# Down-projection groups spread over every cycle of an attention loop

**Profile.** The page is one execution under the profiler, slowest core; times in us unless marked ns, Lnnn a source line. Parts: engine busy times, 40 slices in busy tenths (PEclk is TensorE's granted clock), DMA queues, the critical chain, the costliest instruction groups (busy, mean ns, idle before and its releaser), DMA issues.

```text
span 1769.4 us, 36635 instructions; the slowest of 8 cores (1747.9 to 1769.4 us)
## 1 busy us (share of the span) xinstructions
PE 1565.8 (88%) x13404; PEld 605.4 (34%) x13404; DVE 801.4 (45%) x1032; ACT 1354.3 (77%) x1568; POOL 233.4 (13%) x342
## 2 busy tenths in 40 slices
PE   3876789996677789799999999999999999999988
PEld 1333344542122224233334333334333334333333
DVE  4416778873887848723222332323323223232333
ACT  2435568844699896799996899986999976999920
POOL 1110111121002000211110011110111110121111
PEclk9987899998799999899999899999999999999989
DMA  9953555489658413511110111110111210421037
GB/s 178 235 195 114 172 165 193 155 226 294 223 160 250 165 43 120 161 54 61 55 61 25 31 54 56 61 55 1 55 58 52 61 55 14 119 78 67 26 113 250
DMA packets 57236, 199.57 MB, mean 113 GB/s; under 512 B 8164, under 2 KB 14308, under 8 KB 55272
## 3 DMA queue, kind: packets, MB, share of 16 engines
q1 hardware_dynamic: 28360, 111.24, 20.7%
q0 software_dynamic: 28704, 86.00, 16.5%
HBM read 152.12 MB, written 45.09 MB: 111 GB/s over the span
## 4 chain that ended last, share of the span: by engine, by line
ACT 41%; PE 28%; issue 11%; DMA 8%; DVE 8%; SPq 1%; ACTq 1%; DVEq 0%; POOL 0%; POOLq 0%
ACT PTW L794 39%; PE pw L1344 12%; PE pw L1208 4%; PE pw L1184 3%; DMA twb<-wupT 2%; PE pw L1196 2%; DMA hb<-wdnT 2%; DMA q_sc<-kst 2%; PE pt L1166 2%; DVE asum L920 1%; PE pw L1381 1%; PE pw L1279 1%; DVE stat L865 1%; PE pw L1258 1%; DVE cacc L907 1%
## 5 line engine op out<-in xcount | busy, mean ns | idle before, releaser
L794 ACT ACTIVATE PTW<-pw 128x1024 bf16<-128x1024 f32 x1024 | 978.5, 1022 | 59.5 <-PE pw L1260 54.3
L1258 PE MATMUL pw<-qT,ktg 64*128 64x512 bf16 x1024 | 393.6, 388 | 56.5 <-ACT PTW L794 54.3
L1260 PE MATMUL pw<-qT,ktg 64*128 64x512 bf16 x1024 | 396.5, 390 | 0.0
L1279 PE MATMUL pw<-PTW,vg 128*32 128x512 bf16 x4096 | 321.6, 391 | 7.7 <-DVE rd L1039 7.7
L1344 PE MATMUL pw<-xf,wup 128*128 128x512 bf16 x1024 | 222.3, 379 | 2.1 <-ACT hT L802 2.1
L1258 PEld LDWEIGHTS pw<-qT,ktg 64*128 64x128 bf16 x1024 | 94.3, 93 | 371.5 <-issue 339.5
L1362 PE MATMUL pw<-wdn_b,hT 64*128 64x512 bf16 x1600 | 220.0, 376 | 0.0
L1288 PE MATMUL pw<-PTW,ones_bf 128*32 128x512 bf16 x2048 | 202.9, 386 | 0.0
L619 POOL DMA_DIRECT2D recs<-rd x128 | 64.8, 512 | 640.1 <-DVE rd L1041 638.3
L1344 PEld LDWEIGHTS pw<-xf,wup 128*128 128x128 fp8e4 x1024 | 99.6, 98 | 124.6 <-issue 5.6
L802 ACT ACTIVATE hT<-pw 128x512 bf16<-128x512 f32 x128 | 76.0, 597 | 84.7 <-PE pw L1344 84.7
(11 more groups left out here) (131 smaller groups left out, 1554.5 us busy)
## 6 DMA issues: line engine op xcount, KB each, us to landing
xbuf<-x_rot SPq DMA_DIRECT2D x14, 2048.0 KB, 11.1
twb<-wdnT SPq DMA_DIRECT2D x28, 512.0 KB, 3.9
twb<-wupT SPq DMA_DIRECT2D x27, 512.0 KB, 8.7
hb<-wupT SPq DMA_DIRECT2D x24, 512.0 KB, 5.1
kt_sc<-kst POOLq DMA_DIRECT2D x16, 512.0 KB, 9.0
vp_sc<-vst POOLq DMA_DIRECT2D x16, 512.0 KB, 6.8
hb<-wdnT SPq DMA_DIRECT2D x16, 512.0 KB, 18.8
recs<-rd POOLq DMA_DIRECT2D x128, 64.0 KB, 1.9
```

The costliest lines, as they stand in the source:

```text
L794: s.activation(PTW[n % NPT][:, :], pW[n % 2][:, :], AF.Exp, bias=0.0, scale=SCALE).then_inc(a_e, 1)
L1258: t.matmul(pW[n % 2][:, 0:QTS], ktg[0:64, kc * 128:(kc + 1) * 128], qT[g % 2][0:64, col:col + QTS], start=True, stop=True)
L1260: t.matmul(pW[n % 2][:, 512:512 + QTS], ktg[64:128, kc * 128:(kc + 1) * 128], qT[g % 2][64:128, col:col + QTS], start=True, stop=True).the ...
L1279: ins = t.matmul(pNum[quad * 32:quad * 32 + 32, 0:QTS], vg[:, kc * 128 + quad * 32:kc * 128 + quad * 32 + 32], PTW[n % NPT][:, hd * 512:hd ...
```

**Timings so far.**

- time, median of 3 runs (lowest, highest): 1766.85 us (1766.23, 1767.26)
- profiled execution: time, span of its slowest core: 1771.14 us, 1769.4 us
- spans of the 8 cores: 1747.9 to 1769.4 us
- PE busy: 1565.8 us (88%)
- ACT busy: 1354.3 us (77%)
- DVE busy: 801.4 us (45%)
- exponentials (L794): busy; idle ahead of them: 978.5 us, 59.5 us (54.3 us until PE's scores)
- down matmuls (L1362): first, last start: 737.5 us, 1693.8 us

**Task.**

```python
xn = _layernorm(x)
# attention: 16 heads of 64; keys and values from xn after a depthwise
# convolution with stride 2 (8192 -> 4096 rows)
att = softmax(einsum('bhnd,bhmd->bhnm', q, k) * scale)
attn = einsum('bhnm,bhmd->bhnd', att, v) @ out_w.T + out_b
# feed-forward with ternary weights, rms-normalised input of each linear
h = gelu(ternary_linear(xn, w_up))        # 1024 -> 4096
ffn = ternary_linear(h, w_down)           # 4096 -> 1024
x = x + attn + ffn
```

**Patch.** Each stretch of `DNC` is still cut into eight groups of the same cycles (the last stretch ends at 512 in place of 513). A group's 32 down steps are spread over all of its cycles, where the last cycle of a group had none; the next group's first steps come in the very next cycle. VectorE's two additions are taken up in the cycle that holds the last steps, not the cycle after. `out_cycle`, which keeps `block_out` away from the ends of groups, uses the moved ends.

```diff
 UPC = (109, 212, 312, 412)
-DNC = ((116, 212), (216, 312), (316, 412), (416, 513))
+DNC = ((116, 212), (216, 312), (316, 412), (416, 512))
...
     for lo, hi in DNG:
-        n = hi - lo - 1
+        n = hi - lo
         done += 32 * min(max(c + 1 - lo, 0), n) // n
     return done
...
-            for i in dn_groups(c - 1):
+            for i in dn_groups(c):
                 down_out(i)
```

**Predicted.** The prediction took ScalarE as the bound, 23.3 us a group, TensorE at 23.4 with the wait. Starvation of 0.15 us x 31 boundaries added 4.7 us, the row-scale spreads cancelling the spreading's gain: 1771.5 us, range 1766 to 1779.

**Effect.** The edit cost 0.78% of the run time.

The changed kernel is slower: 1779.82 us (median of 6 runs, 1774.77 to 1787.52) against 1766.54 us, a ratio of 1.0078 with a 95% interval of 1.0048 to 1.0108. The profiled execution took 1787.52 us, its slowest core 1786.0 us. Numbers of one core are of the slowest core of each profile (core 5 in both of these), where no other core is named. Of the 16.6 us by which core 5's span grew, 6.7 lie ahead of its first exponential (424.2 us in place of 417.5), in the front stage, which the change leaves alone; from 100 to 200 us its granted clock was 0.74, and 0.84 before.

The account below looks back on a forecast made before the run.

Parts of the forecast that it names:

- ScalarE sets the pace, 0.969 us an exponential: Where the down groups run: ScalarE's 32 exponentials take 31.01 us, 1.94 us a cycle of two, TensorE almost as full at 1.95.
- Spreading by itself gains almost nothing, 2 us at most: Down steps over all twelve cycles: TensorE needs 22.5 us against ScalarE's 23.3, already nearly gapless; gain 2 us at most.
- The wait is about 0.8 us, 0.9 with the weight load: At a group start: first down step waits for VectorE's second addition, 0.8 us, 0.9 with a weight load that can't be prefetched.
- ScalarE starves for 0.1 to 0.3 us; 0.15 x 31 boundaries: At group starts: scores behind the waiting step are one exponential ahead, so ScalarE idles; estimate 0.15 us x 31, 4.7 us.
- the lead of the scores: At group starts: TensorE's lead of one exponential; in the not-slower case it swallows the 0.8 us wait, leaving 1767 us.
- The row-scale spreads take up the gain: The two row-scale spreads, which stood in an idle cycle, use up the gain from spreading, 2 us at most.

**Why the prediction was wrong.**

The prediction had the direction (slower) and the wait that causes it, but its 1771.5 us was too little: 1779.8 us were measured, 13.3 us slower in place of 4.7, just over the range's end of 1779, with three of the six runs below it.

The main cause of the slowdown is the wait at the start of each group (32 down steps into two accumulator banks, then VectorE's two additions out of them). With the idle cycle gone, the first down step of a group needs the banks while VectorE is still adding the group before. TensorE mostly stands 0.74 us for it, 26 times, 20.2 us in all on the slowest core, and its cycle grows from 1.76 to 2.65 us. Putting the first steps behind the value matmuls of their cycle, with all else as changed, took these waits away at all but one boundary and brought the kernel to 0.9998 of the time of the kernel before (1770.06 us, against 1771.09 beside it).

**"ScalarE sets the pace, 0.969 us an exponential": this step failed.** The 0.969 us was about half of TensorE's cycle of 1.95 us, which ScalarE followed. The kernel before itself had the row that says so, from a stretch without down steps:
```profile
601.04 1.94 ACT L794 ACTIVATE PTW<-pw 128x1024 bf16<-128x1024 f32 x2 [3.82 <-PE pw L1260]
```
Two exponentials take 1.94 us and one by itself 1.02, so the second starts 0.92 us behind the first: 22.1 us for 24, well under the 23.2 us that a group took in the kernel before. With the additions cut to 64 of 512 columns, so that no first step waits for them, and the moved division put back, the same 24 exponentials took 22.67 us and the kernel 0.9908 of the time before. The same cut in the kernel before, where the idle cycle hides the additions, left it at 0.9991.

**"Spreading by itself gains almost nothing, 2 us at most": failed with it.** TensorE was the bound in the cycles with three steps, and in the idle cycle it had too little to do and waited for ScalarE. The kernel before, in the idle cycle that begins at 804.89 and behind it:
```profile
805.58 0.37 PE L1258 MATMUL pw<-qT,ktg 64*128 64x512 bf16 x1 [0.29 <-ACT PTW L794]
...
806.66 0.39 PE L1258 MATMUL pw<-qT,ktg 64*128 64x512 bf16 x1
...
808.61 0.39 PE L1258 MATMUL pw<-qT,ktg 64*128 64x512 bf16 x1
```
The idle cycle took 1.77 us, and the cycle of two steps behind it 1.95, where 1.76 do without a wait. Spread over all cycles, a group went from 23.2 to 22.67 us once the wait was gone, 0.5 us each, some 16 us for the kernel. The change thus has two large terms: about 0.5 us a group won, about 0.9 lost. Over 28 boundaries the loss is some 24 us, so an estimate of the sum is 8 us; the changed kernel with the division put back was 0.47% slower, 8.3 us. Of the 13.3 us this leaves 5; the moved division's 2.3, told below, are in them, and the rest lies within the interval of the measured ratio.

**"The wait is about 0.8 us, 0.9 with the weight load": held.** 0.74 us are recorded as the wait, and 23.54 - 22.67 = 0.87 us is what it adds to a group. That the difference is the weight load is not shown.

**"ScalarE starves for 0.1 to 0.3 us; 0.15 x 31 boundaries": the mis-sized term.** ScalarE's idle time at a boundary was 0.54 us, and a group grew by 0.3 to 0.4 us net of the gain, 9.1 us over the 24 ordinary groups that follow one. The 0.15 came out of a small difference: 22.5 + 0.9 = 23.4 us for TensorE against 23.3 for ScalarE. Its first term took a step off 1.95 us as 1.73 for a cycle of two, which measured 1.77, so that the twelve cycles take 22.7 and 23.5 with the wait; and the group of before, which the 23.3 stand for, was 23.2. The prediction also let the lead of the scores swallow most of the wait, but a wait of the engine that is the bound goes into the period. The 31 boundaries were 28, as the first group of a stretch follows none directly.

**What the prediction left out.** Moving the ends of groups moved the divisions of the attention sums, because the schedule keeps the two apart by a rule. At two boundaries a division of some 5 us of VectorE's time then stood ahead of the additions; the two groups grew by 3.1 us together, and putting the division back made them 1.8 and 0.5 us shorter, as long as the others. Behind a stand of 4.11 us on core 6 the granted clock fell to 1.2 GHz too.

**"The row-scale spreads take up the gain" (of 2 us at most): near for the spreads, wrong for the gain.** The two groups with a spread of the row scales ahead of them grew by 2.2 us together, but the gain that this was to take up was some 16 us. On core 1 TensorE stood 0.95 us there for the additions and then 0.69 for VectorE's copy of the spread, a wait that the kernel before has too. Its granted clock was 0.51 in the stretch after, where six down matmuls took 1.49 us in place of 0.81; before, no core shows the lower clock there.
```profile
1145.68 0.38 PE L1313 MATMUL pw<-dg,ones_bsq 128*128 128x128 bf16 x4 [0.95 <-DVE twb L1110]
...
1147.07 0.61 PE L1362 MATMUL pw<-wdn_a,hT 64*128 64x512 bf16 x4 [0.69 <-DVE bcf L1070]
...
1149.57 1.49 PE L1362 MATMUL pw<-wdn_a,hT 64*128 64x512 bf16 x6
```
```profile
1148.00:1151.40 3.40, 3.40 (x22) 0.76 (x14) 1.81 (x6) 2.05 (x2) 0.00 (x0) 0.51 0.00 0
```

**What to carry to other kernels.**

When two engines both look full, compare each one's pace with its own pace where the other has nothing extra to do: the one that speeds up there is the follower. An idle slot that hides a drain of the accumulators can be given up only if the next user of the banks comes after the drain; moving that user behind other work of its cycle turned the loss of 0.8% into 0.2% gained, once the division was put back too. And when a schedule is derived by rules from one another's times, list what else a moved time moves.

**What the runs showed of the hardware.**

ScalarE's rows hide free time. Its exponentials last 1.02 us each while they can follow one another at 0.92, so at TensorE's 0.97 us a piece they still overlap and leave no gap: ScalarE shows 99% busy (39.76 of 40 us) and could still go 5% faster.
```profile
800.00:840.00 40.00, 39.33 (x444) 13.08 (x442) 14.65 (x14) 39.76 (x42) 5.45 (x7) 1.00 0.15 48
```
This is the windows view of the kernel before; the fourth pair after the length is ACT's. The Trainium skill, "ScalarE: Activation LUTs", section "What ACT_TABLE_LOAD costs", says that back-to-back ACTIVATEs overlap by about 93 ns; the trace agrees, with 1.02 - 0.92 = 0.10 us. The Trainium skill, "Perfetto Trace Analysis", section "Identifying the Most-Contended Engine", takes the occupancy of ScalarE for a fair measure of how near it is to its limit; here it read those 5% too high, enough to name the wrong engine as the bound, and the measurement decides.
